# A loop over time steps with bodies of three steps in place of seven

## The chip, the core and the metric

The kernel runs on one core of one Trainium2 chip. The metric is the device time of one execution in microseconds (us), the median of three runs; lower is better. A core has five engines with an instruction stream each: PE (TensorE, matmuls; the profile shows its weight loads apart, as PEld), DVE (VectorE), ACT (ScalarE), POOL (GpSimd) and SP (SyncE, which issues the DMA transfers here). They meet through semaphores alone.

## What is computed

Two recurrences over T = 32 time steps, the second fed by the first, for a batch of 32 and 256 features. The first is a GRU cell; its outputs are added to the input. The second takes that sum as its drive and makes one Runge-Kutta step of fourth order per time step, which needs four products with a 256 x 256 matrix one after the other.

```python
def cell(h, x):
    gi = x @ W_ih + b_ih
    gh = h @ W_hh + b_hh
    i_r, i_z, i_n = jnp.split(gi, 3, axis=-1)
    h_r, h_z, h_n = jnp.split(gh, 3, axis=-1)
    r = jax.nn.sigmoid(i_r + h_r)
    z = jax.nn.sigmoid(i_z + h_z)
    n = jnp.tanh(i_n + r * h_n)
    h_new = (1.0 - z) * n + z * h
    return (h_new, h_new)
...
def _derivative(q, p, drive, coupling, bias):
    i_couple = jnp.tanh(q) @ coupling.T
    dq = q - q ** 3 / 3.0 - p + drive + i_couple + bias
    dp = EPSILON * (q + ALPHA - BETA * p)
    return (dq, dp)

def _rk4_step(q, p, drive, coupling, bias):
    dq1, dp1 = _derivative(q, p, drive, coupling, bias)
    dq2, dp2 = _derivative(q + 0.5 * DT * dq1, p + 0.5 * DT * dp1, drive, coupling, bias)
    dq3, dp3 = _derivative(q + 0.5 * DT * dq2, p + 0.5 * DT * dp2, drive, coupling, bias)
    dq4, dp4 = _derivative(q + DT * dq3, p + DT * dp3, drive, coupling, bias)
    q_next = q + DT / 6.0 * (dq1 + 2 * dq2 + 2 * dq3 + dq4)
    p_next = p + DT / 6.0 * (dp1 + 2 * dp2 + 2 * dp3 + dp4)
    return (clip(q_next), clip(p_next))
...
x = x + GRU over time(cond, x)
x = x + Runge-Kutta over time(cond, cond, x)
```

## The kernel before

Features lie on the 128 partitions; 256 features are two halves of 32 batch columns each, so a state tile is 128 x 64. All inputs are loaded once, and the weights are split into two float16 parts each, so that a product takes three passes of PE. A time step i does the Runge-Kutta stages s = 0 to 3 of one step and, between them, the GRU cell of the next.

Each stage of a step goes around the engines once. DVE seeds an accumulator in PSUM (ps_c_first in stage 0, ps_c_other in the others) with everything but the product. ACT takes the tanh of the stage's q into t. DVE takes from it the float16 rest t2. PE adds 12 products of 128 x 32 to the seed (eight from t, four from t2). DVE then forms the next q from the accumulator and cub, the cube term; in stage 3 that is qraw, the unclipped state that ends a step. The next step begins on DVE with q<-qraw, the clip (line 577), and its t2 (line 584). PE fills the time between with the products of the GRU gates (ps_r, ps_z, ps_i, ps_h), and with two unread products in each of two gaps (ps_unread, line 392).

No scheduler reorders anything: each engine's program is written out by hand in its own block, and every wait is on a semaphore's count for step i. All four compute engines run the same `loop`, each over its own `body`. Steps that differ are written out ahead of and behind a hardware loop: `for i in range(1, start)` ahead of it, the last three behind it. The hardware loop `eng.Fori(start, T - 1 - UNROLL, UNROLL)` holds UNROLL bodies and jumps back at its end, on each engine by itself. With T = 32 and UNROLL = 7, start is 2: step 1 stands ahead, the loop makes four passes over steps 2 to 8, 9 to 15, 16 to 22 and 23 to 29 with three jumps back, and steps 30 to 32 stand behind. SP stores each step's result from a loop of its own that does not depend on UNROLL.

Of the kernel before, what the change touches and what calls it, by code (L numbers as in the profile page):

```python
# [24 lines left out]
HALVES = 2  # L25
W = HALVES * B
WSCALE = 256.0
UNROLL = 7
XFIRST = 3

DT = 0.01
# [41 lines left out]
def build(nc, x_in, cond_in, wih_in, whh_in, biases_in, coup_in, fbias_in, out):  # L73
# [9 lines left out]
    with ctx:  # L83
# [114 lines left out]
        def loop(eng, body):  # L198


            start = T - 2 - (T - 3) // UNROLL * UNROLL
            for i in range(1, start):
                body(i)
            with eng.Fori(start, T - 1 - UNROLL, UNROLL) as i:
                for j in range(UNROLL):
                    body(i + j)
# [560 lines left out]
```

## Time and profile before

| | |
|---|---|
| median of three runs | 198.72 us (197.66 to 199.28) |
| span of the profiled execution | 196.7 us |
| PE busy | 154.6 us (79%), 4228 matmuls |
| DVE busy | 170.4 us (87%), 911 instructions |
| ACT busy | 139.7 us (71%), 776 instructions |
| POOL busy | 128.2 us (65%), 422 instructions |
| granted TensorE clock, mean | 0.658 |

The span runs from the first to the last instruction of one profiled execution; its own time outside the profiler is not recorded, and the three times stand 1.0 to 2.6 us above its span. Busy shares are averages; register, branch and semaphore instructions are not counted in them. "issue" in a wait or in the chain is time in which an engine waited for nothing that the profile shows.

### The profile page before, as it was taken

What the parts mean: (1) busy time and instruction counts of PE and PEld (TensorE: products, weight loads), DVE (VectorE), ACT (ScalarE), POOL (GpSimd) and SP (SyncE); (2) the same over time, 40 slices, a digit from 0 to 9 for tenths busy, and PEclk for the clock granted to TensorE, in tenths of its full rate; (3) what the DMA queues carried; (4) which work ended last, traced back from release to release, by engine and by line L of the source; (5) the groups of instructions that cost most, each with busy time, mean ns of one, the idle gap of its engine ahead of it and who ended that gap; (6) DMA issues with size and microseconds to landing.
All of it is one profiled execution on the core that took longest, in us unless ns stands there. A gap on an engine that the chain in (4) does not pass through costs nothing.

```text
span 196.7 us, 11844 instructions
## 1 busy us (share of the span) xinstructions
PE 154.6 (79%) x4228; PEld 132.4 (67%) x4228; DVE 170.4 (87%) x911; ACT 139.7 (71%) x776; POOL 128.2 (65%) x422
## 2 busy tenths in 40 slices
PE   0189898999956999988748989998279899988752
PEld 0178787878745778877638777787268778877631
DVE  2699999999965999999938999999389999999994
ACT  5676887787754877877737777777267877787751
POOL 3847687777763677777636777776357777777650
PEclk9999669675755567678555585558555855576855
DMA  4930000000000000000000000000000000000000
GB/s 101 339 159 3 13 12 10 11 4 12 12 10 10 7 7 13 10 10 10 10 3 10 10 10 10 10 10 10 7 10 10 10 10 10 9 4 12 10 8 13
DMA packets 5958, 4.67 MB, mean 24 GB/s; under 512 B 5012, under 2 KB 5140, under 8 KB 5912
## 3 DMA queue, kind: packets, MB, share of 16 engines
q1 hardware_dynamic: 5912, 3.98, 7.0%
q8 instruction: 38, 0.62, 1.3%
q14 instruction: 8, 0.07, 0.1%
HBM read 2.93 MB, written 1.05 MB: 20 GB/s over the span
## 4 chain that ended last, share of the span: by engine, by line
PE 48%; DVE 32%; issue 14%; ACT 2%; DMA 2%; SPq 1%
PE ps_c_other L318 20%; DVE ps_c_other L574 8%; PE ps_c_first L318 8%; PE ps_r L318 6%; PE ps_h L318 4%; DVE cub L574 4%; DVE q L574 4%; DVE base L574 4%; PE ps_i L318 3%; DVE rh L574 3%; DVE npre L574 3%; PE ps_unread L392 2%; PE ps_z L318 2%; DVE t L584 2%; DVE pacc L574 2%
## 5 line engine op out<-in xcount | busy, mean ns | idle before, releaser
L318 PE MATMUL ps_c_other<-t,cp 128*128 128x32 bf16 (+1 forms) x1152 | 54.1, 187 | 13.7 <-DVE ps_c_other L574 11.1
L318 PEld LDWEIGHTS ps_c_other<-t,cp 128*128 128x128 f16 x1152 | 42.6, 103 | 31.4 <-DVE ps_c_other L574 26.7
L470 ACT ACTIVATE t<-q 128x64 f32<-128x64 f32 x97 | 24.8, 256 | 31.2 <-DVE q L574 31.0
L474 ACT ACTIVATE sq<-q 128x64 f32<-128x64 f32 x128 | 31.2, 244 | 4.6 <-DVE q L577 2.1
L283 POOL TENSOR_TENSOR base<-sp,sdrive 128x64 f32<-128x64 f32 x64 | 19.2, 322 | 22.0 <-ACT sp L458 22.0
L574 DVE SCALAR_TENSOR_TENSOR cub<-sq,q 128x64 f32<-128x64 f32 x128 | 31.9, 249 | 1.6
L574 DVE SCALAR_TENSOR_TENSOR base<-q,base 128x64 f32<-128x64 f32 x128 | 32.4, 253 | 0.0
L584 DVE TENSOR_TENSOR t<-t 128x64 f16<-128x64 f32 x128 | 31.6, 247 | 0.2
L574 DVE SCALAR_TENSOR_TENSOR ps_c_other<-q,base 128x64 f32<-128x64 f32 x96 | 30.3, 315 | 0.1
L318 PE MATMUL ps_c_first<-t,cp 128*128 128x32 bf16 (+1 forms) x384 | 17.6, 187 | 13.9 <-issue 11.1
L318 PE MATMUL ps_r<-xhl,wih 128*128 (+1 forms) x384 | 19.1, 189 | 9.3 <-DVE wih L574 9.3
L318 PEld LDWEIGHTS ps_c_first<-t,cp 128*128 128x128 f16 x384 | 14.7, 104 | 16.8 <-issue 11.7
L318 PEld LDWEIGHTS ps_r<-xhl,wih 128*128 128x128 f16 x384 | 15.9, 104 | 9.7 <-issue 7.7
L392 PE MATMUL ps_unread<-wih 128*128 128x128 f16 x128 | 21.8, 266 | 0.0
L309 POOL TENSOR_TENSOR h<-h 128x64 f16<-128x64 f32 x30 | 10.5, 350 | 16.7 <-ACT h L458 16.6
L318 PE MATMUL ps_r<-h,whh 128*128 128x32 f16 x384 | 20.1, 185 | 0.1
L287 POOL TENSOR_TENSOR base<-sq,base 128x64 f32<-128x64 f32 x64 | 19.1, 320 | 0.0
L574 DVE SCALAR_TENSOR_TENSOR pacc<-q,pacc 128x64 f32<-128x64 f32 x62 | 18.9, 306 | 0.0
L318 PE MATMUL ps_h<-h,whh 128*128 128x32 f16 x384 | 18.5, 185 | 0.0
L318 PE MATMUL ps_z<-xhl,wih 128*128 (+1 forms) x384 | 15.8, 185 | 2.3 <-issue 2.3
L463 ACT ACTIVATE xb<-x,fbias 128x32 f32 (+1 forms) x64 | 16.6, 307 | 0.0
L470 ACT ACTIVATE t<-qraw 128x64 f32<-128x64 f32 x31 | 7.9, 256 | 11.9 <-DVE qraw L574 11.9
(89 smaller groups left out, 428.2 us busy)
## 6 DMA issues: line engine op xcount, KB each, us to landing
out_dram<-outb SPq DMA_DIRECT2D x32, 32.0 KB, 1.5
x<-x_dram SPq DMA_DIRECT2D x1, 928.0 KB, 7.8
wih<-wih_dram SPq DMA_DIRECT2D x2, 384.0 KB, 3.4
whh<-whh_dram SPq DMA_DIRECT2D x2, 384.0 KB, 5.6
coup<-coup_dram SPq DMA_DIRECT2D x1, 256.0 KB, 6.0
x<-x_dram SPq DMA_DIRECT2D x1, 96.0 KB, 2.2
h<-cond_dram SPq DMA_DIRECT2D x1, 32.0 KB, 1.9
brow<-biases_dram SPq DMA_DIRECT2D x1, 12.0 KB
```

The source lines that it names most:

```text
L283: pool.tensor_tensor(base[s][0][:, :], sp0[s][:, :], sdrive[:, :], ALU.add).then_inc(base_ready[s][0], 1)
L287: pool.tensor_tensor(base[s][1][:, :], sq0[s][:, :], base[s][0][:, :], ALU.add).then_inc(base_ready[s][1], 1)
L309: pool.tensor_tensor(h2[:, :], h[:, :], h1[:, :], ALU.subtract).then_inc(h2_ready, 1)
L318: return pe.matmul(ps[:, half * B : (half + 1) * B], w[:, k, tile * P : (tile + 1) * P], mov, start=start, stop=True, skip_group_check=True)
L392: pe.matmul(ps_unread[:, 0:P], wih1[:, 0, 0:P], wih1[:, 0, 0:P], start=True, stop=True, skip_group_check=True)
L463: last = act.activation(xb[:, k * B : (k + 1) * B], x[:, bass.ds(t * W + k * B, B)], ACT.Identity, bias=fbias[:, k : k + 1])
L470: act.activation(t[:, :], point[:, :], ACT.Tanh).then_inc(t_ready[s], 1)
L474: act.activation(sq[:, :], q[s][:, :], ACT.Square, scale=(STEP[s] / 3) ** 0.5).then_inc(sq_ready[s], 1)
L574: return dve.scalar_tensor_tensor(out_, in0, scalar, in1, op0, op1)
L584: dve.tensor_tensor(t2[:, :], t[:, :], t1, ALU.subtract).then_inc(t2_ready[s], 1)
```

## The change

UNROLL is 3 in place of 7. start becomes 3: steps 1 and 2 stand ahead of the loop, the loop makes nine passes of three steps over steps 3 to 29 with eight jumps back, and steps 30 to 32 stand behind it as they did. The work of a step is unchanged, and so is its order on each engine.

```diff
 W = HALVES * B
 WSCALE = 256.0
-UNROLL = 7
+UNROLL = 3
 XFIRST = 3
```

On PE the program before runs from the third body of the loop straight into the fourth (ps_h<-h,whh ends a step, ps_c_first<-t,cp begins the next; a row stands for so many matmuls in a row, ISA and REGISTER_ALU are register instructions):

```order
L318 MATMUL ps_r<-h,whh 128x32 x4
L318 MATMUL ps_h<-h,whh 128x32 x4
L318 MATMUL ps_c_first<-t,cp 128x32 x12
L318 MATMUL ps_z<-h,whh 128x32 x12
L324 MATMUL ps_r<-pick_both,bsp 128x32 x2
L318 ISA
L318 MATMUL ps_r<-xhl,wih 128x32 x2
```

In the changed program the end of the third body on PE is the end of the loop:

```order
L318 MATMUL ps_r<-h,whh 128x32 x4
L318 MATMUL ps_h<-h,whh 128x32 x4
L204 REGISTER_ALU
L204 COMPARE_AND_BRANCH
L318 MATMUL ps_c_first<-t,cp 128x32 x12
L318 MATMUL ps_z<-h,whh 128x32 x12
L324 MATMUL ps_r<-pick_both,bsp 128x32 x2
L318 MATMUL ps_r<-xhl,wih 128x32 x12
```

The jump now stands between the third body and step 30, and four of the seven bodies are gone from between the loop's head and its jump.

On DVE, before, at the end of the third body of the loop (p0_ready, qraw_ready and the like are the semaphores that the row waits for):

```order
L574 SCALAR_TENSOR_TENSOR qraw<-ps_c_other,cub 128x64 [waits cub_ready3,c_ready3]
L574 SCALAR_TENSOR_TENSOR ps_c_first<-p,sdrive 128x64 [waits p0_ready,sdrive_ready]
L577 TENSOR_SCALAR q<-qraw 128x64 [waits qraw_ready]
L574 SCALAR_TENSOR_TENSOR base_0<-p,sdrive 128x64 [waits sdrive1_ready]
L583 REGISTER_ALU
L584 TENSOR_TENSOR t<-t 128x64 [waits t_ready0]
```

And in the changed program, at the same place:

```order
L574 SCALAR_TENSOR_TENSOR qraw<-ps_c_other,cub 128x64 [waits cub_ready3,c_ready3]
L574 SCALAR_TENSOR_TENSOR ps_c_first<-p,sdrive 128x64 [waits p0_ready,sdrive_ready]
L204 REGISTER_ALU
L204 COMPARE_AND_BRANCH
L577 TENSOR_SCALAR q<-qraw 128x64 [waits qraw_ready]
L574 SCALAR_TENSOR_TENSOR base_0<-p,sdrive 128x64 [waits sdrive1_ready]
L584 TENSOR_TENSOR t<-t 128x64 [waits t_ready0]
```

The jump comes between the seed of the next step's first stage and the clip that the next step begins with.

## Rows read from the trace of the kernel before

**Rows 1.** The page, the chain that ended last, by engine.

```profile
PE 48%; DVE 32%; issue 14%; ACT 2%; DMA 2%; SPq 1%
```

**Rows 2.** The chain in order of time: start us, us, what.

```profile
56.84 3.38 issue
...
62.27 0.73 issue
...
97.45 3.55 issue
...
138.17 3.52 issue
```

**Rows 3.** Waits from 56 to 64 us: engine, line, waited for; total, times, longest.

```profile
PE ps_c_first L318 <- issue: 3.4, 1, 3.4
DVE q L574 <- PE ps_c_first L318: 2.9, 1, 2.9
```

**Rows 4.** Timeline of DVE, qraw, each step's end: start us, us, what, idle before.

```profile
56.24 0.23 DVE L574 SCALAR_TENSOR_TENSOR qraw<-ps_c_other,cub 128x64 f32<-128x64 f32 x1
...
65.04 0.23 DVE L574 SCALAR_TENSOR_TENSOR qraw<-ps_c_other,cub 128x64 f32<-128x64 f32 x1 [0.15 <-PE ps_c_other L318]
...
70.34 0.23 DVE L574 SCALAR_TENSOR_TENSOR qraw<-ps_c_other,cub 128x64 f32<-128x64 f32 x1
...
80.94 0.23 DVE L574 SCALAR_TENSOR_TENSOR qraw<-ps_c_other,cub 128x64 f32<-128x64 f32 x1
...
86.23 0.23 DVE L574 SCALAR_TENSOR_TENSOR qraw<-ps_c_other,cub 128x64 f32<-128x64 f32 x1
...
96.85 0.23 DVE L574 SCALAR_TENSOR_TENSOR qraw<-ps_c_other,cub 128x64 f32<-128x64 f32 x1
...
105.78 0.23 DVE L574 SCALAR_TENSOR_TENSOR qraw<-ps_c_other,cub 128x64 f32<-128x64 f32 x1 [0.15 <-PE ps_c_other L318]
...
137.57 0.23 DVE L574 SCALAR_TENSOR_TENSOR qraw<-ps_c_other,cub 128x64 f32<-128x64 f32 x1
...
146.74 0.22 DVE L574 SCALAR_TENSOR_TENSOR qraw<-ps_c_other,cub 128x64 f32<-128x64 f32 x1 [0.15 <-PE ps_c_other L318]
...
178.54 0.23 DVE L574 SCALAR_TENSOR_TENSOR qraw<-ps_c_other,cub 128x64 f32<-128x64 f32 x1
```

**Rows 5.** Windows of one step: stretch, busy us (instructions) by engine, clock, DMA.

```profile
65.00:70.30 5.30, 4.96 (x140) 4.22 (x136) 5.09 (x28) 4.15 (x24) 3.84 (x14) 0.50 0.05 9
81.00:86.20 5.20, 4.59 (x136) 3.98 (x133) 5.04 (x28) 4.16 (x24) 3.77 (x13) 0.83 0.04 9
```

**Rows 6.** DMA queues, 20 to 57 us, the first pass: packets, MB, share.

```profile
q8 instruction: 7, 0.11, 1.3%
q14 instruction: 6, 0.05, 0.4%
```

**Rows 7.** DMA queues, 57 to 178 us, the other three passes (q1: kernel's data).

```profile
q1 hardware_dynamic: 3024, 0.69, 2.7%
q8 instruction: 27, 0.44, 1.5%
```

**Rows 8.** Windows, one pass: stretch, PE, PEld, DVE, ACT, POOL, clock, DMA.

```profile
57.00:97.30 40.30, 33.53 (x924) 28.98 (x924) 35.49 (x196) 29.03 (x168) 26.75 (x91) 0.63 0.04 9
```

**Rows 9.** Timeline of DVE behind a step's end: clip and t2.

```profile
56.84 0.30 DVE L577 TENSOR_SCALAR q<-qraw 128x64 f32<-128x64 f32 x1 [0.24 <-issue]
...
57.20 0.21 DVE L584 TENSOR_TENSOR t<-t 128x64 f16<-128x64 f32 x1
...
65.71 0.21 DVE L584 TENSOR_TENSOR t<-t 128x64 f16<-128x64 f32 x1
...
97.76 0.21 DVE L584 TENSOR_TENSOR t<-t 128x64 f16<-128x64 f32 x1
...
138.47 0.21 DVE L584 TENSOR_TENSOR t<-t 128x64 f16<-128x64 f32 x1
...
179.21 0.21 DVE L584 TENSOR_TENSOR t<-t 128x64 f16<-128x64 f32 x1
```

**Rows 10.** Timeline of ACT and PE around the first jump.

```profile
56.49 0.26 ACT L470 ACTIVATE t<-qraw 128x64 f32<-128x64 f32 x1 [0.36 <-DVE qraw L574]
...
56.57 0.27 PE L318 MATMUL ps_h<-h,whh 128*128 128x32 f16 x4
```

## The prediction

> **What bounds the kernel now.** I read the chain of waits first, by engine, to see whether one engine fills it. It is shared by PE and DVE, and 14% of it is "issue", time in which an engine waited for nothing that the profile shows [rows 1]. For a recurrence that hands work from engine to engine 14% is odd, so I went to the same chain in order of time. The issue pieces are not spread out. There are three long ones, 3.38, 3.55 and 3.52 us, from 56.84, 97.45 and 138.17 us, and behind the first a short one of 0.73 us at 62.27 [rows 2]. The loop runs over steps 2 to 29 in four passes, so it jumps back three times, and the long pieces are these three places. The waits of the stretch around the first say who is late: PE on ps_c_first waits 3.4 us for nothing, DVE then 2.9 us for PE [rows 3]. So one engine's jump stops all the others.
>
> To price a jump I took DVE's write of qraw, which ends a step, as the mark of each step. Between the jumps six steps take 96.85 - 65.04 = 31.81 us, 137.57 - 105.78 = 31.79 and 178.54 - 146.74 = 31.80, that is 5.30 each. The steps with a jump at their head take 65.04 - 56.24 = 8.80, 105.78 - 96.85 = 8.93 and 146.74 - 137.57 = 9.17 [rows 4]. The excess is 3.50, 3.63 and 3.87, in sum 11.0 us, with the short second piece in it. The clock of PE is no part of this price: the step of 65.04 to 70.34 takes 5.30 at a granted clock of 0.50 and the step of 80.94 to 86.23 takes 5.29 at 0.83 [rows 4, 5].
>
> **Why PE's jump is dear.** The DMA queues show two that carry instructions. While the first pass runs, q8 brings 7 packets and q14 brings 6 [rows 6]. From 57 to 178 us, the other three passes, q8 brings 27 packets (0.44 MB, 16 KB each), 9 a pass, and q14 does not appear at all [rows 7]. Three engines together issue 196 + 168 + 91 recorded instructions in a pass, PE 924 matmuls and 924 weight loads [rows 8], so I take q8 to be PE's and q14 that of the others. The others therefore keep their bodies and jump back without a fetch; PE fetches its whole body again in each pass, 9 packets for 1848 instructions, and at a jump stands until the first arrives. The likely reason is size: a store that holds fewer than 9 packets has dropped the head of the body by the time its end is reached.
>
> **The change, part by part.** (1) The three jumps of before go: -11.0 us. (2) Nine passes over steps 3 to 29 have eight jumps. The new body has three sevenths of the instructions, 3 x 264 = 792, or 3/7 x 9 = 3.9 packets; with one more ahead of it some 5. No trace of before shows PE jumping into code that it still has, so this price is bounded from both sides. The upper end is a jump as now, 3.67 on average; the lower end is nothing; a gain is excluded, since a jump adds instructions and removes none. The nearest rows are those of the engines that have their bodies: DVE goes idle 0.24 us behind its jump at 56.84 [rows 9], and ACT runs on with its tanh at 56.49 [rows 10]. I take these, because 5 packets are nearer to what the others keep (6 packets of 8 KB among three of them) than to the 9 that PE loses, and because nothing in the trace shows a fetch for a jump whose body is short.
>
> (3) What is late next at such a jump is DVE's own gap, which today lies under PE's stall. In a step with no jump the subtraction that gives t2 starts 0.67 us behind qraw (65.71 - 65.04, and 179.21 - 178.54 at the place where the loop is left by falling through); behind the three jumps it starts 57.20 - 56.24 = 0.96, 97.76 - 96.85 = 0.91 and 138.47 - 137.57 = 0.90 [rows 4, 9]. That is 0.29, 0.24 and 0.23 late, 0.25 on average. PE's last products of the stage need t2, and DVE itself issues cub, base and the next q in order behind it, so all of this is on the path: 8 x 0.25 = +2.0 us. (4) PE's own gap at a jump into code it has I cost at nothing. Its cover: PE is busy with the ps_h products ahead of its jump until 56.57 + 0.27 = 56.84, the tanh that it waits for ends only at 56.49 + 0.26 = 56.75, and t2 is ready only at 57.20 + 0.21 = 57.41 [rows 9, 10]. If that cover were gone and PE lost as much again as DVE, a jump would cost 0.50, and eight of them 4.0. (5) ACT's jump lies ahead of that tanh, which starts before DVE is back, and POOL has no share in the chain [rows 1]: both at nothing. SP's loop is as it was. (6) A step's work and waits stay, also those of step 2, which now stands ahead of the loop: 0.
>
> The sum is 196.7 - 11.0 + 2.0 = 187.7 us for the span. The median of the times, 198.72, stands 2.0 above the span of the profiled execution, and I keep that distance: **189.7 us**.
>
> The Trainium skill speaks against this change: "Runtime: NRT & Kernel Launch", section "Instruction fetch mechanics", says that an engine looks ahead over a window of two pages of 16 KB only, that a jump to a page outside it waits for a fetch, and that full unrolling is therefore better. By that rule a body of 3.9 packets misses as one of 9 does, and the eight jumps give the first rival below. The trace agrees with it for PE at three places, and not for the three other engines, which jump as often and fetch nothing after the first pass [rows 7]. The same section, and "Advanced Engine Details and Errata", section "Sequencer and Instruction Queues", give PE a store of 128 KB; by that figure the new body would stay in it and the old one, with what is fetched ahead, would not, and the sum would be as above.
>
> **The rivals.** First, PE misses at each jump whatever the body's length, because what it keeps behind itself is shorter than the new body, or because a jump empties it. For it speaks that all three jumps of PE in the trace miss, and that none of them shows how much it keeps; against it, that the other engines keep theirs. The price is eight jumps at 11.0 / 3 = 3.67, 29.3 in place of 11.0: a span of 196.7 + 18.3 = 215.0, a time of **217.0**. It decides as soon as PE keeps fewer than about 5 packets of 16 KB. Second, jumps that cost nothing at all, if DVE's gap is made up within the step: 198.72 - 11.0 = **187.7**. Against it stands that the six steps behind each jump take 31.8 us alike, with nothing left in DVE's 5.30 us to make up 0.25. Third, the loop keeps its price because the issue time belongs to something else that recurs there, or the bodies come out alike: **198.7**. The rows of the program speak against it, since the jump now stands behind the third step on each engine.
>
> **How the numbers follow.** The forecast has 0.79, free jumps 0.06, a miss at each jump 0.13, no change 0.02. A measurement of this kernel tells about 1% from no change, so faster takes the first two, 0.85; within 1% 0.02; slower 0.13. For the range I take the forecast's own bounds: below, free jumps, 187.7, less 0.7 because the three times spread by 1.6; above, a jump at 0.50, 198.72 - 11.0 + 4.0 = 191.7, plus the same 0.7. That is 187.0 to 192.4 and holds the first two cases but for a few parts in a hundred; the miss at each jump and no change, 0.15 together, are left out. A range up to 217 would name times between that no case gives.
>
> **What would show it.** In the profile after, no issue piece of over 1 us on PE behind step 2, eight places where DVE goes idle some 0.2 us ahead of q<-qraw, steps of 5.30 within a pass and about 5.55 at its head, q8 silent in the middle of the run as q14 is today, and a share of issue in the chain of a few per cent. Step (2) is wrong if PE's issue pieces of 3.5 us are there eight times; step (3) if the steps at a jump measure 5.30 or well over 5.6; step (4) if PE's gap, not DVE's, ends last there. What would make the whole wrong is a store of PE that is smaller than 5 of its packets, which nothing in the trace of before excludes.

## The result, and the profile after

The changed kernel takes 190.22 us (median of four runs, 189.96 to 190.57) against 198.51 for the kernel before beside it: a ratio of 0.9583, 95% interval 0.9550 to 0.9616. The profiled execution has a span of 188.7 us and a time of 190.45.

The chain of waits of the changed kernel by engine, as in [rows 1], and below it all waits for nothing ("issue") of over 0.5 us in total between 20 and 180 us (engine, line, waited for; total, times, longest):

```profile
PE 45%; DVE 38%; issue 10%; DMA 3%; SPq 1%; ACT 1%; DVEq 0%
```

```profile
DVE q L577 <- issue: 1.6, 8, 0.2
POOL xhl L275 <- issue: 1.6, 8, 0.2
PEld ps_c_first L318 <- issue: 0.6, 3, 0.2
```

PE's waits of 3.4 to 3.6 us [rows 2, 3] are gone. What is left at a jump is a gap of 0.2 on DVE, eight times, and one of the same size on POOL.

The DMA queues of the changed kernel while the first pass runs (20 to 43 us), then from 43 to 160 us, seven passes, as in [rows 6, 7]:

```profile
q8 instruction: 4, 0.07, 1.2%
q14 instruction: 3, 0.02, 0.4%
```

```profile
q1 hardware_dynamic: 3168, 0.72, 2.8%
```

Once the first pass is over no queue brings instructions: q8 is as silent as q14 was before. Over the whole run q8 falls from 38 packets to 8.

The timeline of DVE around the first jump, the second and the last (start us, us, what; qraw ends a step, as in [rows 4, 9]):

```profile
41.11 0.23 DVE L574 SCALAR_TENSOR_TENSOR qraw<-ps_c_other,cub 128x64 f32<-128x64 f32 x1
41.72 0.29 DVE L577 TENSOR_SCALAR q<-qraw 128x64 f32<-128x64 f32 x1 [0.24 <-issue]
42.06 0.21 DVE L584 TENSOR_TENSOR t<-t 128x64 f16<-128x64 f32 x1
...
57.29 0.22 DVE L574 SCALAR_TENSOR_TENSOR qraw<-ps_c_other,cub 128x64 f32<-128x64 f32 x1
...
62.83 0.22 DVE L574 SCALAR_TENSOR_TENSOR qraw<-ps_c_other,cub 128x64 f32<-128x64 f32 x1
...
154.09 0.23 DVE L574 SCALAR_TENSOR_TENSOR qraw<-ps_c_other,cub 128x64 f32<-128x64 f32 x1
...
159.63 0.22 DVE L574 SCALAR_TENSOR_TENSOR qraw<-ps_c_other,cub 128x64 f32<-128x64 f32 x1
```

The step from 57.29 to 62.83 has a jump at its head and takes 5.54, the one from 154.09 to 159.63 as well; before, such a step took 8.80 to 9.17. t2 starts 42.06 - 41.11 = 0.95 us behind qraw, where a step with no jump has 0.67.

The chain at the first jump runs through these rows and not through PE's jump:

```profile
41.26 0.10 DVE ps_c_first L574
41.35 0.27 issue
41.62 0.04 DVEq L204
41.67 0.05 issue
41.72 0.29 DVE q L577
...
42.07 0.22 DVE t L584
```

### The profile page after: what moved, and what is told of

Same layout as the page of the kernel before. It is cut to its first block, busy times and chain, and to the rows that moved or that the text cites. A ratio compares the mean times of both kernels' runs of the same rounds, so it can differ in the third digit from the quotient of the medians.

```text
span 188.7 us, 11903 instructions
## 1 busy us (share of the span) xinstructions
PE 157.0 (83%) x4228; PEld 132.7 (70%) x4228; DVE 171.8 (91%) x911; ACT 139.7 (74%) x776; POOL 127.6 (68%) x422
## 4 chain that ended last, share of the span: by engine, by line
PE 45%; DVE 38%; issue 10%; DMA 3%; SPq 1%; ACT 1%; DVEq 0%
PE ps_c_other L318 20%; DVE ps_c_other L574 9%; PE ps_c_first L318 8%; DVE base L574 5%; DVE q L574 5%; DVE cub L574 5%; PE ps_r L318 4%; PE ps_h L318 4%; PE ps_i L318 4%; DVE rh L574 3%; DVE t L584 3%; DMA whh<-whh_dram 3%; DVE npre L574 3%; PE ps_unread L392 2%; DVE pacc L574 2%
## 5 line engine op out<-in xcount | busy, mean ns | idle before, releaser
L318 PE MATMUL ps_c_other<-t,cp 128*128 128x32 bf16 (+1 forms) x1152 | 55.0, 188 | 14.1 <-DVE ps_c_other L574 10.6
L574 DVE SCALAR_TENSOR_TENSOR ps_c_other<-q,base 128x64 f32<-128x64 f32 x96 | 30.8, 321 | 0.1
L318 PE MATMUL ps_r<-xhl,wih 128*128 (+1 forms) x384 | 18.1, 189 | 9.0 <-DVE wih L574 8.9
L318 PE MATMUL ps_c_first<-t,cp 128*128 128x32 bf16 (+1 forms) x384 | 18.8, 188 | 4.8 <-ACT t L470 1.1
L318 PEld LDWEIGHTS ps_r<-xhl,wih 128*128 128x128 f16 x384 | 15.4, 105 | 9.1 <-issue 8.8
L309 POOL TENSOR_TENSOR h<-h 128x64 f16<-128x64 f32 x30 | 10.6, 353 | 15.9 <-ACT h L458 15.7
L318 PEld LDWEIGHTS ps_r<-h,whh 128*128 128x128 f16 x384 | 14.9, 102 | 1.1 <-issue 0.9
```

The costliest lines, as they stand in the source:

```text
L309: pool.tensor_tensor(h2[:, :], h[:, :], h1[:, :], ALU.subtract).then_inc(h2_ready, 1)
L318: return pe.matmul(ps[:, half * B : (half + 1) * B], w[:, k, tile * P : (tile + 1) * P], mov, start=start, stop=True, skip_group_check=True)
L574: return dve.scalar_tensor_tensor(out_, in0, scalar, in1, op0, op1)
```

## The experiments

All of them change the helper `loop` so that an engine can be given a body length of its own; 0 writes its steps out. The diff of the first, with cuts:

```diff
-        def loop(eng, body):
...
+        def loop(eng, body, unroll=UNROLL):
+            if unroll == 0:
+                for i in range(1, T - 2):
+                    body(i)
...
-            loop(pe, body)
+            loop(pe, body, 7)
```

My theory: PE keeps a limited number of packets of its instructions (its store); a jump is dear, a stall, when its target is no longer among them, and otherwise costs the gap on DVE alone. The rivals: the other engines' bodies matter as well; the price of a jump grows with the length of the body; the gap at a jump belongs to PE. Ratios are to the kernel before, run beside it on the same chip.

**PE alone back to seven steps** (the diff above).

> PE's loop has bodies of seven steps again, the other engines keep three. Size of PE's body alone (my theory): PE's three jumps cost 3.5 to 3.9 us each again and DVE keeps its eight gaps of 0.24, one of them beside a jump of PE: 190.2 + 11.0 - 0.2 = 201.0 us, above even the kernel before; q8 brings 9 packets in each pass again. Rival, the gain comes from shorter bodies on the other engines too: clearly below 198.5.

201.27 us, ratio 1.0119 (1.0074 to 1.0165). The chain again has three long issue pieces, with short ones behind them, and q8 brings 27 packets from 58 to 181 us:

```profile
57.94 3.25 issue
...
63.24 0.80 issue
...
98.95 3.26 issue
...
104.27 1.06 issue
...
140.21 3.50 issue
...
145.77 1.04 issue
```

```profile
q8 instruction: 27, 0.44, 1.5%
```

PE's body alone gives back 201.27 - 190.22 = 11.1 us (10.6 by the two ratios, since the kernel before took 198.82 beside it and 198.51 beside the changed one), what the prediction took from three jumps. The rival of the other engines' bodies falls.

**PE alone at three steps, the others at seven** (`UNROLL = 7`, `loop(pe, body, 3)`).

> PE's loop has bodies of three steps, the other engines have seven. My theory: no stall of PE; DVE has three gaps of 0.24 in place of eight: 190.2 - 5 x 0.24 = 189.0 us. Rival, the 0.24 at a jump is PE's own jump: 190.2. Rival, the other engines' size matters: 194 or more.

188.01 us, ratio 0.9459 (0.9429 to 0.9488). The wait of DVE for nothing ahead of the clip is there three times:

```profile
DVE q L579 <- issue: 0.7, 3, 0.2
```

The eight jumps of PE show no wait of PE for nothing, and two of 0.2 us on its weight loads. This is 1.0 below what I expected. Half of it is in the first and the last steps, which here are those of the kernel before (below, "point by point").

**DVE without a loop, the others at three** (`loop(dve, body, 0)`).

> DVE's 32 steps are written out without a loop, the other engines loop over three steps. My theory, the gap at a jump is DVE's own and all of it is on the path: the steps at a jump fall from 5.54 to 5.30, 190.2 - 8 x 0.24 = 188.3 us. Rival, PE's, ACT's or POOL's jumps cost as much where DVE's is gone: 190.2, or between.

187.46 us, ratio 0.9424 (0.9389 to 0.9459). The eight jumps of PE, ACT and POOL are still there, POOL's with its gap, and cost nothing that shows against the kernel with no loop at all (187.69, below). The gap on the path is DVE's.

**Six steps on every engine** (`UNROLL = 6`), three jumps as in the kernel before.

> Bodies of six steps on every engine: steps 1 to 5 ahead of the loop, four passes, three jumps as in the kernel before. PE's body is 6.4 packets. If PE keeps eight packets (which seven steps with one ahead exceed and this does not): no stall, three gaps of DVE, 190.2 - 5 x 0.24 = 189.0 us. Rival, PE keeps only some five: three stalls, 188.3 + 3 x 3.67 = 199.3 us. Rival, the price of a jump grows with the body's length: six sevenths of it, some 198.

Neither: the six runs took 189.60, 194.88, 195.37, 200.21, 201.60 and 206.99 us, in steps of some 5.8 from the lowest, which fits none, one, two and three stalls, though only one of them was profiled. That one, of 201.60, has two stalls, at the first jump and the third, and none at the second. Long issue pieces of its chain:

```profile
73.36 4.79 issue
...
79.26 1.71 issue
...
143.16 4.51 issue
...
148.78 1.97 issue
```

After a stalled jump q8 brings 9 packets within the pass (72 to 110 us); in the pass behind the second jump (110.5 to 142 us) it brings none:

```profile
q8 instruction: 9, 0.15, 1.9%
```

```profile
q1 hardware_dynamic: 864, 0.20, 2.9%
```

So the same jump in the same program is dear or free, and a price that grows with the body's length is excluded: this looked like a store just full. I tried to move the body against the borders of the packets, by products that nothing reads, ahead of PE's first one:

```diff
+            pe.wait_ge(picks, 1)
+            for _ in range(77):
+                pe.matmul(ps_unread[0:B, 0:8], pick_both[:, :], pick_both[:, 0:8], start=True, stop=True, skip_group_check=True)
             gates_of_x = ((ps_r, r_cols, pick_both), (ps_i, n_cols, pick_ih), (ps_z, z_cols, pick_both))
```

> Bodies of six steps, and 77 unread products of 8 columns (154 instructions, 0.6 of a packet) ahead of PE's first product, where PE waits for the weights; the outputs are the same. They move the loop's body in PE's packets so that it touches seven and ends in the middle of one. If PE keeps eight whole packets, seven and one ahead stay: no stall in any run, three gaps of DVE, 189.0 us with a spread of 1. Rivals: the six-step kernel is unsteady by itself, then 189 to 207 again as without the products; PE keeps fewer than eight, then three stalls in each run, 199 or more.

> The same with 38 unread products (76 instructions, 0.3 of a packet): the body, of the same length, now touches eight packets and with one ahead needs nine. If whole packets count: three stalls in every run, 188.3 + 3 x 3.67 = 199.3 us, or up to 206 if a stall costs 5.9 as in the six-step kernel, with a small spread. If only the body's length counts, the same time as with 77 products.

With 77 products 188.50 us (188.17 to 189.24), ratio 0.9475 (0.9448 to 0.9503); with 38 products 188.43 (188.02 to 188.97), ratio 0.9465 (0.9438 to 0.9491). No stall in either: the DMA queues of the 38-product kernel from 74 to 168 us show the kernel's data alone.

```profile
q1 hardware_dynamic: 2592, 0.59, 2.9%
```

The first expectation held, the second failed. Either any lead cures the kernel, or I had the borders in the wrong place; with the borders shifted to fit these three runs, 20 products should stall every time.

> Bodies of six steps with 20 unread products (40 instructions, 0.16 of a packet) ahead of PE's first one. The runs with 0, 38 and 77 put the packets' borders some 0.2 earlier than I had taken them: without products the body enters an eighth packet with its last 25 instructions, with 38 and 77 it touches seven. With 20 it starts ahead of a border and enters the eighth packet 65 instructions before its end, so that the packet ahead is surely fetched before the jump and needs a ninth place. If PE keeps eight: a stall at each of three jumps in every run, 188.3 + 3 x 3.67 = 199.3 us, 206 if each costs 5.9. Rival, any added product cures the six-step kernel, or PE keeps nine: 188.4 as with 38 and 77.

208.41 us in the median (207.28 to 208.78), ratio 1.0473 (1.0430 to 1.0517). Three stalls, each with a second one behind it, and 22 packets on q8 from 74 to 168 us:

```profile
72.75 4.43 issue
...
77.77 2.10 issue
...
110.84 4.75 issue
...
116.17 2.18 issue
...
149.34 4.33 issue
...
154.26 2.57 issue
```

```profile
q8 instruction: 22, 0.36, 1.8%
```

The kernels with 20 and with 38 products differ by 36 instructions ahead of the loop and by 20 us; 19 of them lie in the three steps with a jump (11.61, 12.05 and 12.02 against 5.61, 5.54 and 5.57). It is thus not the number of steps or jumps that decides, but where the body lies against the packets' borders. How many packets PE keeps is worked out and stands in no row: eight, if one is fetched ahead and the oldest is dropped, fit all six kernels with a loop of six or seven steps on PE; seven or nine fit fewer. A stall here costs more than with seven steps (4.4 and 2.1 against 3.4 and 0.7); q8 brings two packets at this jump where it brought one before, which I take to be the packet ahead and the target, but the rows don't say which is which.

**DVE at fourteen steps, the others at three** (`loop(dve, body, 14)`): does another engine lose a long body too?

> DVE has bodies of fourteen steps (one jump, behind step 15), the others three. If DVE loses the head of a long body as PE does: one stall of some 3.5 us on the kernel without a DVE loop, 187.5 + 0.2 + 3.5 = 191 us, and packets on q14 in the second half. If DVE keeps all of it: 187.7 us.

189.66 us, ratio 0.9521 (0.9486 to 0.9556). DVE's one jump, at 93.8 us, has a wait of PE's kind:

```profile
DVE q L579 <- issue: 2.7, 1, 2.7
```

Packets on q14 are no proof by themselves, since the kernel whose DVE has no loop brings 6 from 60 to 168 us as well. What counts is that q14 goes on behind the jump, in the second pass over the same code: 2 packets from 60 to 93.8 us, then 6 from 93.8 to 168, where with three steps it brought none from 60 to 168.

```profile
q14 instruction: 2, 0.02, 0.1%
...
q14 instruction: 6, 0.05, 0.2%
```

The stall is 2.7 in place of 3.5, the kind is the same. It also shows that each engine has a limit of its own: DVE loses a body of 14 x 28 = 392 recorded instructions, where PE keeps one of 792.

**No loop at all** (0 on all four engines).

> All 32 steps written out on PE, DVE, ACT and POOL, no loop. My theory: no jump, no stall, fetching ahead keeps up as in the first pass: as with DVE's loop alone gone, 187.5 us. Rival, long straight code stalls at each new packet: 33 packets at 0.1 us and more, above 190.

187.69 us, ratio 0.9431 (0.9403 to 0.9458). Straight code is fetched in time: steps take 5.30. Over the whole run q8 brings 33 packets for 4228 matmuls and as many weight loads, some 256 a packet:

```profile
q8 instruction: 33, 0.54, 1.2%
```

**Two steps on every engine** (`UNROLL = 2`), thirteen jumps.

> Bodies of two steps on every engine: step 1 ahead, fourteen passes, thirteen jumps. If a jump into code that is kept costs DVE's gap of 0.24 us and nothing more: 190.2 + 5 x 0.24 = 191.4 us. Rival, a shorter body leaves the gaps less cover (PE's own adds up): 193 or more; rival, the gaps are made up within a pass: 190.2.

187.06 us, ratio 0.9410 (0.9384 to 0.9435): below the expected 191.4 and not above the kernel with no loop. All three expectations fail. Only the first jump costs (a step of 5.56); from then up to the end of the loop a step takes 5.27 in the mean, 5.29 with a jump and 5.25 without. Of what is made up some 0.2 comes back behind the loop, where step 31 takes 5.49. The timeline of DVE at a jump:

```profile
82.72 0.23 DVE L576 SCALAR_TENSOR_TENSOR qraw<-ps_c_other,cub 128x64 f32<-128x64 f32 x1
82.86 0.22 DVE L576 SCALAR_TENSOR_TENSOR ps_c_first<-p,sdrive 128x64 f32<-128x64 f32 x1
83.18 0.20 DVE L579 TENSOR_SCALAR q<-qraw 128x64 f32<-128x64 f32 x1
83.29 0.34 DVE L576 SCALAR_TENSOR_TENSOR base<-p,sdrive 128x64 f32<-128x64 f32 x1
83.56 0.21 DVE L586 TENSOR_TENSOR t<-t 128x64 f16<-128x64 f32 x1
```

DVE's gap is 83.18 - 83.08 = 0.10, not 0.24, and the profile lists no wait of DVE for nothing at any jump. t2 still starts 0.84 behind qraw, 0.17 late, and that is made up later in the step, where some instructions take 0.21 to 0.27 that take 0.35 to 0.39 with three steps. The next two runs asked whether POOL's jump sets that rhythm (`loop(pool, body, 2)` in the changed kernel; `loop(pool, body, 3)` in the two-step one).

> POOL has bodies of two steps, the other engines three (eight jumps of DVE). With two steps everywhere DVE's instructions that take 0.35 us beside POOL's took 0.21 at some places, and a step with a jump 5.27. If POOL's jump each second step is what sets that: the eight gaps are made up, 188.3 us or below. Rival, DVE's own jumps set it: 190.2 as with three everywhere.

> POOL has bodies of three steps, the other engines two (thirteen jumps of DVE). If POOL's jump each second step made the gaps up: they are on the path again, 190.2 + 5 x 0.24 = 191.4 us. Rival, DVE's own jumps set it: 187.1 as with two everywhere.

188.64 us, ratio 0.9487 (0.9454 to 0.9520), and 187.97, ratio 0.9461 (0.9430 to 0.9491). POOL does not decide it. With POOL alone at two steps the eight gaps of DVE are still there:

```profile
DVE q L579 <- issue: 1.6, 8, 0.2
```

and with POOL alone at three none is listed. So the short gap goes with bodies of two steps on the engines other than POOL; why, the runs don't show. That the first of the two is 1.6 us faster than the changed kernel with the same gaps is open in the main. Its trace has a hint: a step with a jump of DVE takes 5.53 or 5.54 where POOL jumps too and 5.41 to 5.45 where POOL doesn't, 0.4 us over four such steps. A share of POOL's jump of some 0.1 us is thus not excluded.

## Why the prediction was right, point by point

The forecast was 189.7 us, measured 190.22; the direction, the place and the size are those of its steps.

Step (1), the three dear jumps, 11.0 us: shown. They vanish from the chain, and PE's body alone brings 11.1 back. That PE stands until the packet arrives is only part of it: at the first jump of before the packet is under way from 57.45 to 58.56 us, and PE's next product starts at 60.22. What fills the 1.7 us between, no run shows.

Step (2), a jump of PE into kept code: taken at nothing, from what the other engines showed and a guess at PE's store. Shown by the silence of q8 and by the missing waits; the six-step kernels show that the guess on size was the right kind of reason. The sizes were off: at 256 a packet the old body of 1848 recorded instructions fills 7.2 packets and not the 9 that each pass fetched, and the new one 3.1 and not 3.9, which made the step safer than it looked. It was also the step with the least behind it, and in that the forecast had luck: with a store of four packets in place of about eight the first rival could have come true. The reading that each jump out of a window of two packets stalls, which the prediction weighed from the Trainium skill ("Runtime: NRT & Kernel Launch", "Instruction fetch mechanics"), is not what PE does here: a body of six steps, over six packets, is jumped back in without a fetch when it lies well. The eight packets of 16 KB that fit the runs are the 128 KB by which the prediction had the new body stay and the old one not.

Step (3), DVE's gap, 8 x 0.25 = 2.0 us: measured as the eight steps at jumps, 5.53 to 5.57, together 44.33 - 8 x 5.30 = 1.9. Taking DVE's loop away takes 2.8 off the time. The statement behind it, that nothing in the step can make the gap up, holds for bodies of three and more and not for two.

Step (4), PE's own gap under cover: right, PE's eight jumps leave the kernel without a DVE loop at the time of the one with no loop.

Step (6) left out a little. The loop is now entered at step 3 in place of 2, and that step takes 5.35 where it took 5.08; the last one 5.02 in place of 4.77. That is 0.5 us, and the profiled execution also ended its first step 0.5 later (20.05 against 19.52), ahead of any jump; over the kernels profiled here that moment lies between 18.9 and 20.2. From the end of step 1 to the end of the kernel the change is worth 177.2 - 168.6 = 8.6 us: 11.0 for the stalls, less 1.9 for DVE's gaps and 0.5 for the steps at the loop's ends. The sum has 9.0.

Of what the profile would show, one line was wrong: issue in the chain is not a few per cent but 10%. 9.7% of 188.7 is 18.3 us, 13.8% of 196.7 was 27.1. The stalls had 12.8 of it before, in six pieces, and the eight new gaps of DVE have some 1.9; the rest of the difference lies in short gaps, of which the new chain has some 2 us more. What is left is for the most part gaps of some 0.05 us between engines, and most of those were there before.

## What to carry to other kernels

Price a hardware loop engine by engine, the longest body first, but each by its own limit: DVE stalled with fewer instructions in its body than PE kept. Look whether the queue that carries an engine's instructions is silent after the first pass: if it is, a jump cost a fraction of a microsecond here; if packets come again in later passes, a step with a jump took 2.7 to 6.7 us longer. Bodies that just fit are the worst to judge, because a few instructions ahead of the loop decide (188.4 or 208.4 us). Fewer jumps are no gain by themselves: three jumps of seven steps cost 11 us, thirteen of two steps nothing that can be measured here.

## What had not been expected of the hardware

A loop at the edge of the store is not steady from run to run (189.6 to 207.0 us for one program), and within a run a jump can be free between two that stall. DVE's gap at a jump was 0.20 to 0.24 us with bodies of three or seven steps and, but for the first jump, 0.10 with bodies of two. And a kernel of thirteen jumps came out at 187.06, at least level with straight code at 187.69.
